# Finals of samples 0 to 6: a relu on ScalarE and an accumulating DMA from GpSimd onto an output that already holds x

**Trace summary.** How to read it: one execution, slowest core, us unless ns; L and a number is a source line. 1 busy time by engine, 2 the same in 40 slices (tenths; PEclk the granted TensorE clock), 3 DMA queues, 4 the chain that set the end, 5 groups by cost and what they waited for, 6 DMA issues and landing times.

```text
span 173.4 us, 3283 instructions; the slowest of 8 cores (171.0 to 173.4 us)
## 1 busy us (share of the span) xinstructions
PE 145.6 (84%) x1014; PEld 99.8 (58%) x1014; DVE 143.9 (83%) x231; ACT 87.8 (51%) x117; POOL 50.2 (29%) x61
## 2 busy tenths in 40 slices
PE   6988978888989899989887797977795899898990
PEld 5866756565765677655654464536463466546540
DVE  0547978999999999999997998999996686694952
ACT  2024388599868756354690698657017006035230
POOL 0001020320026063452008076003932630806600
PEclk9995799999999999999999999999997899999999
DMA  4999990000001233221340016222116236204044
GB/s 136 261 306 323 331 330 30 2 0 0 4 0 31 60 100 89 83 75 56 85 191 4 2 33 219 83 86 103 49 41 247 73 95 214 87 10 189 0 189 189
DMA packets 6960, 19.08 MB, mean 110 GB/s; under 512 B 544, under 2 KB 3744, under 8 KB 6944
## 3 DMA queue, kind: packets, MB, share of 16 engines
q1 hardware_dynamic: 6944, 18.89, 33.0%
HBM read 9.87 MB, written 9.01 MB: 109 GB/s over the span
## 4 chain that ended last, share of the span: by engine, by line
PE 27%; ACT 20%; issue 19%; DVE 19%; DMA 7%; POOL 4%; DVEq 1%; SPq 0%; ACTq 0%; POOLq 0%
PE w_unit L390 9%; DVE g L761 7%; PE out_unit L473 4%; ACT g L551 4%; DMA early_sb<-in_first 4%; ACT cum L535 4%; POOL w L615 3%; PE out_unit L464 3%; ACT g L547 3%; PE head_ps L327 3%; ACT w L526 3%; ACT cum L531 3%; DVE cum L679 3%; DVE cum L664 2%; DVE w L769 2%
## 5 line engine op out<-in xcount | busy, mean ns | idle before, releaser
L615 POOL TENSOR_TENSOR w<-w,g 128x799 f32<-128x799 f32 (+1 forms) x15 | 28.0, 1880 | 35.6 <-ACT g L551 35.1
L761 DVE TENSOR_TENSOR_SCAN g<-scan_unit,g 128x800 f32<-128x800 f32 x16 | 29.6, 1847 | 4.0 <-PE scan_unit L430 3.8
L390 PE MATMUL w_unit<-x,wa_scaled 128*128 128x512 f32 (+1 forms) x64 | 26.8, 544 | 6.7 <-ACT w L526 3.1
L547 ACT ACTIVATE g<-g 128x1600 f32<-128x1600 f32 (+2 forms) x10 | 12.7, 1268 | 30.6 <-DVE g L761 30.6
L327 PE MATMUL head_ps<-idle 128*128 128x224 f32 x92 | 23.7, 402 | 1.8 <-DVE idle L630 1.6
L520 ACT ACTIVATE g<-w_unit,bias_w 128x800 f32<-128x800 f32 x16 | 14.8, 924 | 19.6 <-PE w_unit L390 13.3
L430 PE MATMUL scan_unit<-stack,sel 96*128 96x100 bf16 (+2 forms) x288 | 17.8, 204 | 6.8 <-DVE g L761 3.5
L430 PEld LDWEIGHTS scan_unit<-stack,sel 96*128 96x128 bf16 x288 | 14.7, 98 | 14.4 <-issue 12.1
L651 DVE BATCH_NORM_STATS2 bn<-x 128x6 f32<-128x400 f32 x32 | 16.1, 563 | 8.1 <-DMA x<-in_x 8.1
L464 PE MATMUL out_unit<-x,residual 128*128 128x512 f32 (+2 forms) x48 | 20.2, 546 | 2.2 <-DVE w L769 2.0
L390 PEld LDWEIGHTS w_unit<-x,wa_scaled 128*128 128x128 f32 x64 | 11.7, 200 | 17.3 <-issue 17.1
(11 more groups left out here) (74 smaller groups left out, 201.7 us busy)
## 6 DMA issues: line engine op xcount, KB each, us to landing
x<-in_x SPq DMA_DIRECT2D x7, 800.0 KB, 16.0
out<-w SPq DMA_DIRECT2D x7, 800.0 KB, 3.6
bounce<-parts SPq DMA_DIRECT2D x24, 100.0 KB
stack<-bounce SPq DMA_DIRECT2D x8, 300.0 KB, 3.1
x<-in_x SPq DMA_DIRECT2D x2, 400.0 KB, 4.7
late_sb<-in_second SPq DMA_DIRECT2D x1, 640.0 KB, 9.8
out<-w SPq DMA_DIRECT2D x1, 400.5 KB, 2.7
out<-w SPq DMA_DIRECT2D x1, 399.5 KB, 2.7
```

The costliest lines, as they stand in the source:

```text
L390: last = nc.tensor.matmul(w_unit[:, lo:hi], wa_scaled[n][:, :], xt[n][:, h * HALF + lo:h * HALF + hi], start=True, stop=True)
L547: act.activation(cut(gt[n], h), cut(gt[n], h), ACT.Ln, scale=LN_SCALE).then_inc(lng_done, halves(h))
L615: pool.tensor_tensor(cut(wt[n], h), cut(wt[n], h), cut(gt[n], h), ALU.mult).then_inc(y_done, 1)
L761: dve.tensor_tensor_scan(half(gt[n], h), scan_unit[:, 0:HALF], half(gt[n], h), gt[n][:, HALF - 1:HALF] if h else 1.0, ALU.mult, ALU.add).t ...
```

**Starting point.**

- time, median of 3 runs: 174.67 us (174.33 to 174.69)
- the profiled execution: its own time, and its span: 174.94 us, 173.4 us
- spans of the eight cores: 171.0 to 173.4 us
- VectorE busy: 143.9 us (83%)
- TensorE busy: 145.6 us (84%), of which 23.7 us are the idle matmuls of one line into the head PSUM tiles
- ScalarE busy: 87.8 us (51%)
- GpSimd busy: 50.2 us (29%), of which 28.0 us are 15 `y`
- DMA: 19.08 MB, mean 110 GB/s

**Task.**

```python
def conv(x, Wa, ba, Wp, bp, temp, denom_bias):   # x: (64, 128, 64, 25), 8 heads of 16 channels
    res = x
    w = einsum('nctv,oc->notv', x, Wa) + ba      # then viewed as (N, H, T*V, 16)
    w_sq = w * w
    denom = maximum(cumsum(w_sq, axis=2), 1e-12)
    w_normed = w_sq / denom + denom_bias
    Pi = softmax(sum(w_normed, axis=-1) * temp, axis=2)
    dots = cumsum(w_sq * Pi[..., None], axis=2) / (cumsum(Pi, axis=2) + 1e-08)[..., None]
    y = -(w * Pi[..., None]) / (1.0 + dots)
    y = einsum('nctv,oc->notv', y, Wp) + bp
    return relu(y + res)

out = x + conv(group_norm(x, 32 groups), Wa, ba, Wp, bp, temp, denom_bias)
```

**Modification.** For samples 0 to 6 the final leaves VectorE. SyncE stores x of the sample into the output early on, from the tile that was loaded. The residual matmul uses rstd instead of 1 + rstd. ScalarE reads the PSUM unit and writes relu(z + bias) into the w tile; the unit is then free. GpSimd issues, for each half, a DMA that adds this tile onto the output in HBM; the first half's waits for the store of x. Sample 7 keeps its VectorE final and its stores. The order lists of all five engines are written anew.

```diff
-FINAL_ON_ACT = []
+FINAL_ON_ACT = [0, 1, 2, 3, 4, 5, 6]
...
     "ACT": """
...
+        scalewa.6 scalewa.7 biasw.4 lnc.4 expc.4 lng.0.0 exph.2 expg.0.0 relu.0.0 lng.0.1 expg.0.1 exph.3 sq.5.0
+        relu.0.1 sq.5.1 cw.5.1 lnc.5 cw.6.0 expc.5 exph.4 lng.1 expg.1 relu.1.0 sq.6.0 exph.5 lng.2 expg.2
+        cw.6.1 relu.1.1 sq.6.1 lnc.6 relu.2.0 expc.6 cw.7.0 lng.3 sq.7.0 relu.2.1 expg.3 lnc.7.0 cw.7.1 expc.7.0
+        sq.7.1 exph.6 relu.3.0 lnc.7.1 expc.7.1 relu.3.1 lng.4 expg.4 exph.7 relu.4.0 relu.4.1 lng.5 expg.5
+        relu.5.0 relu.5.1 lng.6 expg.6 lng.7.0 expg.7.0 relu.6.0 relu.6.1 lng.7.1 expg.7.1
...
     "DVE": """
...
-        u.6 maxs.7 scan.4.0 final.3.0 maxh.7 b.4.1 ebias.7 ru.6 invrow.6 scan.4.1 final.3.1 rsum.7 b.5.0 p.7 d.7
-        scan.5.0 u.7 ru.7 b.5.1 invrow.7 final.4.0 final.4.1 scan.5.1 b.6.0 scan.6.0 b.6.1 final.5.0 scan.6.1
-        final.5.1 b.7.0 scan.7.0 b.7.1 final.6.0 scan.7.1 final.6.1 y.7.1 final.7.0 final.7.1
...
+        rsum.6 b.4.1 p.6 ratio.7.0 ratio.7.1 scan.4.1 d.6 u.6 max.7 ru.6 maxs.7 invrow.6 b.5.0 maxh.7 ebias.7
+        scan.5.0 rsum.7 p.7 d.7 u.7 b.5.1 ru.7 invrow.7 scan.5.1 b.6.0 scan.6.0 b.6.1 scan.6.1 b.7.0 scan.7.0
+        b.7.1 scan.7.1 y.7.1 final.7.0 final.7.1
...
     "POOL": """
...
+        rhorow.0 rest.0 biaso.3 lo.0 rhorow.1 rest.1 lo.1 rstd1.4 resid.6 resid.7 biaso.4 y.0.0 addo.0.0 y.0.1
+        rhorow.2 rest.2 lo.2 addo.0.1 rhorow.3 rest.3 lo.3 y.1.0 y.1.1 addo.1.0 rhorow.4 y.2.0 addo.1.1 rest.4
+        y.2.1 lo.4 addo.2.0 rhorow.5 rest.5 y.3.0 y.3.1 lo.5 addo.2.1 addo.3.0 addo.3.1 rhorow.6 rest.6 lo.6
+        y.4.0 y.4.1 addo.4.0 rhorow.7 rest.7 addo.4.1 lo.7 y.5.0 y.5.1 addo.5.0 addo.5.1 y.6.0 y.6.1 y.7.0
+        addo.6.0 addo.6.1
...
     "SP": """
...
+        storex.0 storex.1 out.0.0 out.0.1 out.1.0 out.0.2 storex.2 out.1.1 stack.0 out.1.2 stack.1 storex.3
+        storex.4 out.2.0 out.2.1 out.2.2 stack.2 out.3.0 out.3.1 storex.5 out.3.2 stack.3 out.4.0 out.4.1
+        out.4.2 stack.4 storex.6 out.5.0 out.5.1 out.5.2 stack.5 out.6.0 out.6.1 out.6.2 stack.6 out.7.0 out.7.1
+        out.7.2 stack.7 storeh.7.0 storeh.7.1
...
             def store(n):
-                if n in FINAL_ON_ACT:
-                    sp.wait_ge(x_added, finals(n, 1, True))
-                else:
-                    sp.wait_ge(o_done, finals(n, 1, False))
+                sp.wait_ge(o_done, finals(n, 1, False))
                 sp.dma_start(out_v[n, :, :], wt[n][:, :]).then_inc(stored, 16)
+
+            def store_x(n):
+
+                sp.wait_ge(x_loaded[n], 16)
+                sp.dma_start(out_v[n, :, :], xt[n][:, :]).then_inc(x_stored[n], 16)
...
-            def add_x(n, h):
-
+            def add_out(n, h):
                 pool.wait_ge(relu_done, finals(n, h, True))
-                pool.tensor_tensor(cut(wt[n], h), cut(wt[n], h), cut(xt[n], h), ALU.add).then_inc(x_added, 1)
...
+                if h == 0:
+                    pool.wait_ge(x_stored[n], 16)
+                pool.dma_start(cut(out_v[n], h), cut(wt[n], h), accum_op=ALU.add).then_inc(added, 16)
```

More of the change, by code:

```diff
@@ L63 @@
     "PE": """
[L64 to L73, removed]
@@ L74 @@
-        rho.5.1 res.5.0 res.5.1 inv.6.0 zero.5.1.2 rho.6.0 zero.5.1.4 inv.6.1 proj.5.0 rho.6.1 proj.5.1 res.6.0
-        inv.7.0 res.6.1 rho.7.0 zero.6.1.4 inv.7.1 proj.6.0 rho.7.1 proj.6.1 res.7.0 proj.7.0 res.7.1 proj.7.1
+        busyh.0.12 mean.0 var.0 busyh.0.3 wide.0.0 onehot.0 onehot.1 bias.0 mean.1 busyh.0.1 var.1 wide.0.1
+        bias.1 busyh.0.4 wide.1.0 mean.2 busyh.0.3 wide.1.1 var.2 busyh.0.3 heads.0 wide.2.0 rmax.0 bias.2
+        busyh.1.9 wide.2.1 mean.3 heads.1 wide.3.0 rmax.1 sums.0 var.3 wide.3.1 sums.1 busyz.3 wide.4.0
@@ new lines @@
+        busyh.2.1 bias.3 busyh.2.6 wide.4.1 heads.2 busyh.3.2 wide.5.0 mean.4 busyh.3.1 var.4 inv.0.0 rmax.2
+        busyh.3.4 rho.0.0 bias.4 busyh.3.1 res.0.0 busyh.3.1 inv.0.1 busyh.3.3 heads.3 sums.2 zero.0.0.2 rho.0.1
+        rmax.3 proj.0.0 inv.1.0 res.0.1 rho.1.0 heads.4 sums.3 proj.0.1 inv.1.1 wide.5.1 res.1.0 rho.1.1 rmax.4
+        wide.6.0 zero.1.0.6 inv.2.0 busyh.5.1 sums.4 rho.2.0 busyh.5.2 heads.5 zero.1.0.1 inv.2.1 rmax.5
+        proj.1.0 rho.2.1 res.1.1 wide.6.1 inv.3.0 proj.1.1 rho.3.0 sums.5 res.2.0 proj.2.0 inv.3.1 wide.7.0
@@ L76 @@
+        rho.3.1 res.2.1 proj.2.1 busyh.6.2 heads.6 wide.7.1 inv.4.0 res.3.0 rmax.6 rho.4.0 proj.3.0 sums.6
+        inv.4.1 res.3.1 proj.3.1 rho.4.1 busyh.7.1 res.4.0 heads.7 res.4.1 inv.5.0 rmax.7 zero.4.1.1 rho.5.0
+        zero.4.1.1 sums.7 proj.4.0 inv.5.1 proj.4.1 rho.5.1 res.5.0 res.5.1 inv.6.0 zero.5.1.3 rho.6.0
+        zero.5.1.5 inv.6.1 proj.5.0 rho.6.1 proj.5.1 res.6.0 inv.7.0 res.6.1 rho.7.0 zero.6.1.5 inv.7.1 proj.6.0
+        rho.7.1 proj.6.1 res.7.0 proj.7.0 res.7.1 proj.7.1
     """,
@@ L77 @@
     "ACT": """
[L78 to L82, removed]
@@ L83 @@
-        lnc.5 cw.6.0 expc.5 lng.1 expg.1 sq.6.0 exph.5 sq.6.1 lng.2 cw.6.1 expg.2 lnc.6 cw.7.0 expc.6 sq.7.0
-        sq.7.1 cw.7.1 lnc.7.0 expc.7.0 lnc.7.1 expc.7.1 lng.3 exph.6 expg.3 exph.7 lng.4 expg.4 lng.5 expg.5
-        lng.6 expg.6 lng.7.0 expg.7.0 lng.7.1 expg.7.1
+        devsq.0 rstd.0 scalewa.0 biasw.0 cw.0.0 devsq.1 sq.0.0 rstd.1 scalewa.1 sq.0.1 biasw.1 cw.0.1 lnc.0.0
+        expc.0.0 sq.1.0 cw.1.0 devsq.2 lnc.0.1 expc.0.1 sq.1.1 cw.1.1 rstd.2 scalewa.2 scalewa.3 lnc.1 expc.1
+        biasw.2 cw.2.0 sq.2.0 sq.2.1 cw.2.1 devsq.3 exph.0 sq.3.0 cw.3.0 rstd.3 exph.1 scalewa.4 scalewa.5
@@ new lines @@
+        cw.3.1 sq.3.1 lnc.2 expc.2 biasw.3 cw.4.0 sq.4.0 sq.4.1 cw.4.1 cw.5.0 devsq.4 lnc.3 rstd.4 expc.3
+        scalewa.6 scalewa.7 biasw.4 lnc.4 expc.4 lng.0.0 exph.2 expg.0.0 relu.0.0 lng.0.1 expg.0.1 exph.3 sq.5.0
+        relu.0.1 sq.5.1 cw.5.1 lnc.5 cw.6.0 expc.5 exph.4 lng.1 expg.1 relu.1.0 sq.6.0 exph.5 lng.2 expg.2
+        cw.6.1 relu.1.1 sq.6.1 lnc.6 relu.2.0 expc.6 cw.7.0 lng.3 sq.7.0 relu.2.1 expg.3 lnc.7.0 cw.7.1 expc.7.0
+        sq.7.1 exph.6 relu.3.0 lnc.7.1 expc.7.1 relu.3.1 lng.4 expg.4 exph.7 relu.4.0 relu.4.1 lng.5 expg.5
@@ L97 @@
-        u.6 maxs.7 scan.4.0 final.3.0 maxh.7 b.4.1 ebias.7 ru.6 invrow.6 scan.4.1 final.3.1 rsum.7 b.5.0 p.7 d.7
-        scan.5.0 u.7 ru.7 b.5.1 invrow.7 final.4.0 final.4.1 scan.5.1 b.6.0 scan.6.0 b.6.1 final.5.0 scan.6.1
-        final.5.1 b.7.0 scan.7.0 b.7.1 final.6.0 scan.7.1 final.6.1 y.7.1 final.7.0 final.7.1
+        stats.0 stats.1 mr.0 const.0 stats.2 mr.1 cum.0.0 stats.3 cum.0.1 cum.1.0 ratio.0.0 ratio.0.1 cum.1.1
+        max.0 mr.2 maxs.0 stats.4 maxh.0 stats.5 ratio.1 stats.6 max.1 ebias.0 maxs.1 cum.2.0 maxh.1 rsum.0
@@ new lines @@
+        ebias.1 p.0 cum.2.1 d.0 rsum.1 u.0 p.1 ru.0 d.1 invrow.0 u.1 mr.3 ru.1 ratio.2 invrow.1 cum.3.0 stats.7
+        max.2 cum.3.1 maxs.2 cum.4.0 b.0.0 mr.4 maxh.2 cum.4.1 scan.0.0 ebias.2 ratio.3 ratio.4 max.3 b.0.1
+        maxs.3 rsum.2 p.2 scan.0.1 d.2 maxh.3 u.2 b.1.0 ru.2 ebias.3 invrow.2 scan.1.0 max.4 rsum.3 maxs.4 p.3
+        cum.5.0 d.3 b.1.1 u.3 cum.5.1 scan.1.1 maxh.4 ru.3 ebias.4 invrow.3 b.2.0 ratio.5 scan.2.0 max.5 rsum.4
+        maxs.5 p.4 b.2.1 maxh.5 d.4 ebias.5 u.4 scan.2.1 ru.4 cum.6.0 b.3.0 invrow.4 scan.3.0 cum.6.1 rsum.5 p.5
@@ L100 @@
+        b.3.1 d.5 u.5 scan.3.1 ratio.6 ru.5 invrow.5 cum.7.0 max.6 b.4.0 maxs.6 maxh.6 ebias.6 scan.4.0 cum.7.1
+        rsum.6 b.4.1 p.6 ratio.7.0 ratio.7.1 scan.4.1 d.6 u.6 max.7 ru.6 maxs.7 invrow.6 b.5.0 maxh.7 ebias.7
+        scan.5.0 rsum.7 p.7 d.7 u.7 b.5.1 ru.7 invrow.7 scan.5.1 b.6.0 scan.6.0 b.6.1 scan.6.1 b.7.0 scan.7.0
+        b.7.1 scan.7.1 y.7.1 final.7.0 final.7.1
     """,
     "POOL": """
-        rstd1.0 resid.0 biaso.0 rstd1.1 resid.1 biaso.1 rstd1.2 biaso.2 resid.2 resid.3 rstd1.3 biaso.3 resid.4
@@ L103 @@
-        resid.5 rstd1.4 resid.6 resid.7 rhorow.0 rest.0 lo.0 rhorow.1 rest.1 lo.1 rhorow.2 rest.2 lo.2 y.0.0
-        biaso.4 y.0.1 rhorow.3 rest.3 lo.3 y.1.0 y.1.1 rhorow.4 rest.4 lo.4 y.2.0 y.2.1 rhorow.5 y.3.0 rest.5
-        y.3.1 lo.5 rhorow.6 rest.6 lo.6 y.4.0 y.4.1 rhorow.7 rest.7 lo.7 y.5.0 y.5.1 y.6.0 y.6.1 y.7.0
+        rstd1.0 resid.0 biaso.0 rstd1.1 resid.1 biaso.1 rstd1.2 biaso.2 resid.2 resid.3 rstd1.3 resid.4 resid.5
+        rhorow.0 rest.0 biaso.3 lo.0 rhorow.1 rest.1 lo.1 rstd1.4 resid.6 resid.7 biaso.4 y.0.0 addo.0.0 y.0.1
@@ L106 @@
+        rhorow.2 rest.2 lo.2 addo.0.1 rhorow.3 rest.3 lo.3 y.1.0 y.1.1 addo.1.0 rhorow.4 y.2.0 addo.1.1 rest.4
+        y.2.1 lo.4 addo.2.0 rhorow.5 rest.5 y.3.0 y.3.1 lo.5 addo.2.1 addo.3.0 addo.3.1 rhorow.6 rest.6 lo.6
+        y.4.0 y.4.1 addo.4.0 rhorow.7 rest.7 addo.4.1 lo.7 y.5.0 y.5.1 addo.5.0 addo.5.1 y.6.0 y.6.1 y.7.0
+        addo.6.0 addo.6.1
     """,
     "SP": """
-        out.0.0 out.0.1 out.0.2 stack.0 out.1.0 out.1.1 out.1.2 out.2.0 stack.1 out.2.1 out.2.2 stack.2 out.3.0
-        out.3.1 out.3.2 stack.3 store.0 out.4.0 out.4.1 store.1 out.4.2 stack.4 store.2 out.5.0 out.5.1 out.5.2
@@ L110 @@
-        stack.5 out.6.0 out.6.1 store.3 out.6.2 stack.6 out.7.0 store.4 out.7.1 out.7.2 stack.7 store.5 store.6
```

(24 more changed lines are left out.)

**After the run.** The kernel now needs 4.7% more time.

The changed kernel takes 182.41 us (median; 182.28 to 184.64) against 174.68 us for the kernel before in the same comparison: a ratio of 1.0473, 95% interval 1.0427 to 1.0518. It is slower by about 8 us, where 169.7 us was forecast. Ratios here compare undisturbed runs alone, so that one of them can differ a little from the ratio of two medians.

The account below looks back on a forecast made before the run. VectorE was taken to bound the kernel up to about 120 us, then a chain of small steps. 174.67 us, less 7 gained, plus 2 for GpSimd's DMA issues, gave about 169.7 us; range 165.5 to 176.5.

Parts of the forecast that it names:

- 2 us on the chain: GpSimd: a few of the 14 DMA issues stand ahead of `y` or of parts on the chain, costing 2 us.
- land like a plain store: End of the kernel: the last additions land well before sample 7's store ends, taking little more than plain stores' 3.6 us.
- the 1.88 us allowed: GpSimd: each DMA issue was estimated to hold it no longer than a `y`, 1.88 us.
- its strongest to the other side: Slow accumulating DMAs delay parts and `y` on GpSimd and share engines with bounces: about 179 us; slower overall 0.24.
- 14 steps of 1 us: The slower case: 1 us on each of 14 steps uses up the gain and gives about 179 us.
- a gain of 7: Whole kernel: 5 us from removed VectorE finals and 2 us in the tail make 7 us less.
- 5 of 7 us of removed finals: Where VectorE is full: some 7 us of finals removed, 5 counted as gain since ScalarE's lists grow longer.
- 2 us of the tail: Tail: scans no longer queue behind finals, saving about 0.5 to 1 us for each of three samples, so 2 us.
- half of the 14 removed finals, 7 us: VectorE: about half of the removed finals, some 7 us, were said to lie where it is full.

**Why the prediction was wrong.**

The forecast was 169.7 us, faster by 5; the kernel takes 182.4 us, slower by 8. Two steps failed, and the first one explains the direction.

**The price of the adds was sought on the wrong engine: this is the main cause.** The prediction charged the 14 adding DMAs with GpSimd's time to issue them, 2 us on the chain, and let them land like a plain store. The issue was within the bound: 0.88 us each, below the 1.88 us allowed. But with every add cut from 400 KB to 4 KB, and all issues of GpSimd and their order left in place, the kernel took 174.0 us: some 8.4 us hang on the bytes. With the same 5.74 MB written plainly from the same queue it took 0.9965 times the time of the kernel before. So it is the adding: a packet of 3196 B that is added took 0.262 us, and 0.126 us a plain one of the same size (sample 7's store); the adds hold the 16 DMA engines for 22.9% of the span, and plain writes of the same bytes for 8.5%.

**The small transfers between the engines pay for it.** Each sample sends 300 KB of parts (rows that VectorE and GpSimd make) through HBM with SyncE's DMAs; they come back as one stack, and TensorE's spreading matmuls wait for it. Parts and stacks of samples 4 to 7 took 33.0 us in sum in the changed kernel, 23.6 us with the small adds and 28.4 us in the kernel before (medians over the cores). The last sample's parts took 7.66 us, against 3.50 with the small adds and 4.62 before. GpSimd issues the adds of sample 4 right beside them: on the slowest core at 142.64 and 144.61 us, the parts from 144.09 to 146.62 us. TensorE then stood idle for 3.6 us until the stack was there. The Trainium skill says ("DMA: Bandwidth & Descriptors", section "SWDGE vs HWDGE vs iDMA") that the DMAs that GpSimd issues and those that SyncE issues feed different queues inside each DMA engine, and that the engine takes turns between them. The trace agrees in part: the adds and the parts stand in different queues, and the parts were slowed all the same, 7.66 against 3.50 us; that the engine takes turns no run here shows.

How the loss divides among these pieces is not settled. With the same bytes written plainly the last sample's parts still took 7.03 us (28.6 us in sum) in a run of 176.2 us; what was gained lay in earlier and faster stacks, so that on the slowest core TensorE took the last one at 155.32 instead of 159.48 us. Nor does the sum alone give the time: without any adds it was 23.4 us, and the kernel took 177.4 us.

The prediction had this way as its strongest to the other side, with 179 us, and gave all slower outcomes a chance of 0.24. Its 179 does not come out of its own terms: 14 steps of 1 us against a gain of 7 are 181.7 us. That the measured time lies near this is luck, as the steps on GpSimd were not what it cost.

**A late wait costs more than its length.** On the slowest core TensorE took the last stack at 159.48 us, 5.9 us later than on the slowest core with small adds (153.60 us), and from there to the end it took 21.3 instead of 18.2 us. TensorE had been idle from 156 to 158 us for the stack; its granted clock was then 0.56 from 158 to 160 us, and 0.82 over these 21.3 us, against 0.95 over the 18.2 us with small adds. That the clock alone makes the 3.1 us is likely, but no run shows it.

**A busy engine was taken for the bound.** The prediction read VectorE's 19.11 and 19.56 us of two stretches of 20 (from 80 to 120 us) as the limit up to 120 us, and took 5 of 7 us of removed finals and 2 us of the tail as gain. With the price of the adds taken out, and GpSimd's issues left in, the relief was worth less than 1 us: 0.9977 of the time before with the new order lists, 0.9962 with those of the kernel before, and both intervals reach 1. One size was off too: it put half of the 14 removed finals, 7 us, where VectorE is full, but 6 of them, 6.15 us, lie before 122 us. With the lists of the kernel before VectorE's busy time from 80 to 120 us fell by 4.4 us (38.67 to 34.27), and the stack that ends this stage came no earlier: VectorE now waited 2.3 us for ScalarE's exp, in front of which the relu had been put, and 3.7 us for TensorE's spreading matmuls. The page before held the hint: VectorE was 83% busy, but had only 19% of the chain that ended last; the rest lay with TensorE, ScalarE, DMA and issues. In the very stretch that was read as VectorE's, this chain has no VectorE instruction for 28 us; it goes over ScalarE, GpSimd and TensorE:

```profile
84.03 1.87 DVE g L761
...
86.55 1.52 ACT cum L535
...
104.98 1.90 POOL w L615
...
108.21 1.58 PE w_unit L390 x4
...
114.25 0.83 DVE w L769
```

The 2 us of the tail did not show either: with the new lists and small adds TensorE is busy there for 19.12 us of 20, of which 5.60 are matmuls of zeros. What else holds that tail no run tests.

**What the new order lists add** is not settled. Full adds cost about 5.0% with the new lists (1.0473 against 0.9977) and 3.3% with those of the kernel before (1.0289 against 0.9962). Without any adds, in the new lists, the kernel took 177.4 us, slower than with small ones, at a mean granted clock of 0.941 to 0.958 on its cores (0.954 to 0.980 with small ones); why was not found.

**What to carry to other kernels.**

A DMA that adds is not a store with a free addition: price it by its packets and by what else must pass through the same DMA engines while it runs, not by the engine that issues it. Before work is taken from the busiest engine, look at its share of the chain that ended last, and at who would keep it waiting next. Where a small transfer stands between two engines, keep bulk transfers away from its moment, above all from the last one.

**What the runs showed of the hardware that was not expected.**

- A row of 3196 B added onto HBM took 0.262 us of a DMA engine (median of 896 packets; the longest 2.1 us), and a plain packet of 3196 or 3200 B 0.126 us. Plain writes from GpSimd went two rows to a packet; adds did not.
- GpSimd took 0.88 us to issue an add of 128 rows, whether of 3.2 KB or of 32 B a row, and 0.58 us to issue the plain write.
- Plain writes beside the parts slowed them too: 7.03 us for the last sample's parts, against 7.66 us beside the adds and 3.50 us beside adds of 8 columns.
- The eight cores' spans lay between 171.0 and 173.4 us before, and between 171.6 and 180.8 us with the adds: the delay hit the cores unequally.
